# Differential attention: transposing the mixed scores instead of the weights, with one-operand work on GpSimd

**Trace summary.** The page is one execution under the profiler, slowest core; times in us unless marked ns, Lnnn a source line. Parts: engine busy times, 40 slices in busy tenths (PEclk is TensorE's granted clock), DMA queues, the critical chain, the costliest instruction groups (busy, mean ns, idle before and its releaser), DMA issues. The chain is left out here.

```text
span 2994.4 us, 68660 instructions
## 1 busy us (share of the span) xinstructions
PE 2451.9 (82%) x25105; PEld 1642.3 (55%) x25192; DVE 2077.1 (69%) x4873; ACT 1834.4 (61%) x3580; POOL 900.5 (30%) x971
## 2 busy tenths in 40 slices
PE   8888868888888698877677677768999677899998
PEld 4433327543333284444444444446888556788988
DVE  5489886677777467799899999985333245566652
ACT  2588864315445453499899898983222333676778
POOL 2233334111111222455555555530000122232223
PEclk9899988869999798899999999998999777899999
DMA  4533311244432213602220222004000458622210
GB/s 167 145 71 70 70 36 69 91 104 54 57 44 28 73 54 106 127 2 30 30 29 2 30 29 25 6 6 169 1 1 1 69 135 146 137 35 32 34 43 8
DMA packets 282121, 177.09 MB, mean 59 GB/s; under 512 B 204736, under 2 KB 241616, under 8 KB 279760
## 3 DMA queue, kind: packets, MB, share of 16 engines
q1 hardware_dynamic: 272640, 164.54, 26.5%
q10 hardware_dynamic: 9168, 8.41, 1.1%
HBM read 113.84 MB, written 54.66 MB: 56 GB/s over the span
## 5 line engine op out<-in xcount | busy, mean ns | idle before, releaser
L1371 ACT ACTIVATE ad_e<-ps,ad_nm 128x1024 f32<-128x1024 f32 (+7 forms) x512 | 383.7, 756 | 67.8 <-DVE ad_nm L1432 65.1
L1432 DVE TENSOR_REDUCE ad_nm<-ps 128x1 f32<-128x1024 f32 (+7 forms) x512 | 369.2, 748 | 22.9 <-PE ps L1300 21.9
L1405 POOL TENSOR_TENSOR ad_e<-ad_e,ad_c 128x128 f32<-128x128 f32 (+7 forms) x256 | 293.3, 1146 | 16.6 <-DVE ad_rz L1445 10.1
L670 ACT ACTIVATE ab_e<-ps 128x512 f32<-128x512 f32 (+3 forms) x384 | 167.0, 490 | 194.2 <-PE ps L585 193.0
L1298 PE MATMUL ps<-fd_k_st,fd_q_st 96*128 96x512 bf16 (+3 forms) x768 | 212.4, 337 | 58.2 <-ACT ad_e L1371 48.5
L395 PE MATMUL ps<-warm,ident_b 128*128 128x512 bf16 x425 | 138.9, 392 | 116.2 <-ACT ad_prT L1356 114.3
L1456 DVE CUSTOM_DVE_ANT_0 ad_t<-ad_e,ad_rz 128x128 f32<-128x128 f32 (+7 forms) x256 | 223.6, 874 | 4.2 <-ACT ad_pr L1379 2.4
L1398 POOL TENSOR_TENSOR ad_e<-ad_e,later_k 128x128 f32<-128x128 f32 x256 | 118.8, 464 | 341.5 <-ACT ad_e L1371 341.5
L1379 ACT ACTIVATE ad_pr<-ad_t,ad_low 128x128 f32<-128x128 f32 (+7 forms) x256 | 200.2, 782 | 0.0
L1313 PE MATMUL ps<-ident,ad_pr 128*128 128x128 f32 x1152 | 173.6, 279 | 24.6 <-ACT ad_pr L1379 24.6
L1923 POOL TENSOR_TENSOR st_it_low<-st_it,st_it_high 128x256 fp32r<-128x256 f32 x128 | 98.6, 782 | 313.1 <-ACT st_it_high L2186 299.7
(11 more groups left out here) (389 smaller groups left out, 7087.4 us busy)
## 6 DMA issues: line engine op xcount, KB each, us to landing
scr_a<-pa_parts SPq DMA_DIRECT2D x24, 512.0 KB, 2.8
fa_q_st<-scr_a SPq DMA_DIRECT2D x24, 512.0 KB, 8.0
split<-f_split SPq DMA_DIRECT2D x16, 768.0 KB, 3.9
fd_q_st<-scr_d SPq DMA_DIRECT2D x48, 256.0 KB, 8.0
g_w<-split SPq DMA_DIRECT2D x8, 1536.0 KB, 17.8
scr_d<-pd_parts SPq DMA_DIRECT2D x20, 384.0 KB, 2.7
st_w_first<-split ACTq DMA_DIRECT2D x5, 1536.0 KB, 9.1
fa_k_st<-scr_a SPq DMA_DIRECT2D x24, 256.0 KB, 8.6
```

The costliest lines, as they stand in the source:

```text
L670: act.activation(e[:, u % ER, h, lo:QB], m.ps[:, n4(u, h) % 3, lo:QB], ACT.Exp, scale=scale).then_inc(s_read[0], 1)
L1371: act.activation(e[:, u % EB, s, 0:L], src, ACT.Exp, bias=nm[:, u % EB, s:s + 1], accum_out=z[:, u % EB, s:s + 1]).then_inc(exped[s], 1)
L1405: pool.tensor_tensor(e[:, k, 1, 0:L], e[:, k, 1, 0:L], c[:, k:k + 1].to_broadcast([P, L]), ALU.mult).then_inc(mixed, 1)
L1432: dve.tensor_reduce(nm[:, u % EB, s:s + 1], src, AX.X, ALU.max, negate=True).then_inc(maxed[s], 1)
```

**Starting point.**

| | us |
|---|---|
| median of 3 runs | 3005.76 (3003.72 to 3008.8) |
| time of the profiled execution | 2996.74 |
| its span | 2994.4 |
| busy PE / PEld | 2451.9 / 1642.3 |
| busy DVE / ACT / POOL | 2077.1 / 1834.4 / 900.5 |

**Computes.**

```python
qd = q.reshape(b, s, H, 2, D)
kd = k.reshape(b, s, H, 2, D)
energy = jnp.einsum('bqhad,bkhad->bahqk', qd, kd)
causal = jnp.triu(jnp.ones((s, s), dtype=bool), 1)
energy = jnp.where(causal, NEG, energy)
scores = jax.nn.softmax(energy / np.sqrt(D), axis=-1)
...
diff = scores[:, 0] - lam * scores[:, 1]
diff = jnp.where(causal, NEG, diff)
diff = jax.nn.softmax(diff, axis=-1)
att = jnp.einsum('bhqv,bvhd->bqhd', diff, v)
```

**Patch.**

- The mixing operation now takes the row maximum, without the negative sign, and writes to one of four buffers instead of two.
- TensorE transposes the mixed scores `t2`, not their exponentials. Into the same PSUM blocks it then adds a product of a 128 x 128 matrix of -1 and a diagonal matrix of the row maxima, repeated over up to four blocks; this subtracts each query's maximum. ScalarE's exponential reads that from PSUM and writes `prT`. The buffer `pr` and all copies to `prT` are gone.
- GpSimd makes the diagonal matrix (`spread_top`) as a third operation of each unit. Its mask becomes an `affine_select`, its scaling a `tensor_scalar` with one tensor operand, two units after the scores instead of one.
- VectorE computes the coefficients for two units at a time, in three operations.
- TensorE issues one warming matmul before each transposition instead of two. ScalarE's second exponential moves from lag 4 to lag 5.

```diff
@@ -1237,35 +1237,28 @@
     z = ph.sb("z", [P, EB, 2])
     rz = ph.sb("rz", [P, EB, 2])
     c = ph.sb("c", [P, EB])
-    t2 = ph.sb("t2", [P, 2, T])
-    low = ph.sb("low", [P, EB])
+    t2 = ph.sb("t2", [P, 4, T])
+    top = ph.sb("top", [P, EB])
+    minus = ph.sb("minus", [P, P], F32R)
+    top_diag = ph.sb("top_diag", [P, 4, P], F32R)
     rz2 = ph.sb("rz2", [P, HG])
-    pr = ph.sb("pr", [P, 2, T])
     prT = ph.sb("prT", [P, 2 * HG, T])
     outT = ph.sb("outT", [P, P])
     lam_step, v_staged = ph.sem("lam_step"), [ph.sem("v_staged0"), ph.sem("v_staged1")]
     two = lambda name: [ph.sem(name + "0"), ph.sem(name + "1")]
-    scored, maxed, exped, copied = two("scored"), two("maxed"), two("exped"), two("copied")
+    scored, maxed, exped = two("scored"), two("maxed"), two("exped")
     masked = ph.sem("masked")
     inv, coef, mixed, lowered = ph.sem("inv"), ph.sem("coef"), ph.sem("mixed"), ph.sem("lowered")
+    weighted_z, minus_set, top_spread = ph.sem("weighted_z"), ph.sem("minus_set"), ph.sem("top_spread")
     p_done, turned, valued = ph.sem("p_done"), ph.sem("turned"), ph.sem("valued")
     out_copied, returned = ph.sem("out_copied"), ph.sem("returned")
     inv2, scaled, mixable = ph.sem("inv2"), ph.sem("scaled"), ph.sem("mixable")
+    maskable, scalable, spreadable = ph.sem("maskable"), ph.sem("scalable"), ph.sem("spreadable")
     def place(u):
         b, t, h = (u // U) % 2, (u // HG) % BT, u % HG
         return b, h, t, (t + 1) * P
-    def copier(u):
-        return 0 if (u // HG) % BT < 4 and u % 2 == 0 else 1
-    def copies(u, x):
-        return sum(copier(v) == x for v in range(u))
-    COPIES = (copies(2 * U, 0), copies(2 * U, 1))
     def short_second(u):
...
                 return run
             def turn(i, u):
                 b, h, t, L = place(u)
-                for x in range(2):
-                    wait(pe, copied[x], i, COPIES[x], copies(u - short_second(u), x))
-                keep_warm(pe, m, 4 + (u % 2 if t < 4 else 0), 2)
-                wait(pe, p_done, i, PER, u + 1)
+                wait(pe, p_done, i, PER, u - short_second(u))
+                keep_warm(pe, m, 4 + (u % 2 if t < 4 else 0), 1)
+                wait(pe, lowered, i, PER, u + 1)
                 for kb in range(t + 1):
                     bank = 4 + (u % 2 if t < 4 else kb // 4)
-                    last = pe.transpose(m.ps[:, bank, (kb % 4) * P:(kb % 4 + 1) * P],
-                                        pr[:, u % 2, kb * P:(kb + 1) * P], m.ident[:])
+                    pe.matmul(m.ps[:, bank, (kb % 4) * P:(kb % 4 + 1) * P], t2[:, u % 4, kb * P:(kb + 1) * P], m.ident[:],
+                              is_transpose=True, start=(kb % 4 == 0), stop=True, skip_group_check=True)
+                if u == 0 and (not isinstance(i, int) or i == 0):
+                    pe.wait_ge(minus_set, 2)
+                wait(pe, top_spread, i, PER, u + 1)
+                for cc in range(t // 4 + 1):
+                    bank = 4 + (u % 2 if t < 4 else cc)
+                    blocks = min(4, t + 1 - 4 * cc)
+                    last = pe.matmul(m.ps[:, bank, 0:blocks * P].rearrange("p (k q) -> p k q", q=P), minus[:],
+                                     top_diag[:, u % 4, None, :].to_broadcast([P, blocks, P]),
+                                     start=False, stop=True, skip_group_check=True)
                 last.then_inc(turned, 1)
             def value(part):
...
                     if h != HG - 1:
                         return
                     if part == 0:
-                        for x in range(2):
-                            wait(pe, copied[x], i, COPIES[x], copies(u + 1, x))
+                        wait(pe, p_done, i, PER, u + 1)
                         wait(pe, out_copied, i, QUADS, u // HG)
                         if t == 0:
                             pe.wait_ge(v_staged[b], (i + u // PER) * 16 + 16)
...
             pipelined(pe, [(0, score(0)), (5, turn), (0, score(1)), (6, value(0)), (7, value(1)), (8, value(2)),
                            (10, turn_back)], PER, ITERS, lead=14)
-        def copy_turned(e, x):
-            def run(i, u):
-                b, h, t, L = place(u)
-                if copier(u) != x:
-                    return
-                wait(e, turned, i, PER, u + 1)
-                wait(e, valued, i, QUADS, u // HG - 1)
-                src = m.ps[:, 4 + u % 2, 0:L] if t < 4 else m.ps[:, 4:6, :].rearrange("p a n -> p (a n)")[:, 0:L]
-                (e.copy if x else e.tensor_copy)(prT[:, u % (2 * HG), 0:L], src).then_inc(copied[x], 1)
-            return run
         @block.scalar
         def _(act):
             act.wait_ge(lam_step, 2)
...
                 return run
             def softmax(i, u):
                 b, h, t, L = place(u)
-                wait(act, lowered, i, PER, u + 1)
-                wait(act, turned, i, PER, u - 1)
-                act.activation(pr[:, u % 2, 0:L], t2[:, u % 2, 0:L], ACT.Exp, bias=low[:, u % EB:u % EB + 1],
-                               scale=-1.0).then_inc(p_done, 1)
+                wait(act, turned, i, PER, u + 1)
+                wait(act, valued, i, QUADS, u // HG - 1)
+                src = m.ps[:, 4 + u % 2, 0:L] if t < 4 else m.ps[:, 4:6, :].rearrange("p a n -> p (a n)")[:, 0:L]
+                act.activation(prT[:, u % (2 * HG), 0:L], src, ACT.Exp).then_inc(p_done, 1)
             def copy_out(i, u):
                 if u % HG == HG - 1:
...
                     wait(act, returned, i, QUADS, u // HG)
                     act.copy(outT[:], m.ps[:, 6, 0:P]).then_inc(out_copied, 1)
-            pipelined(act, [(0, exps(0)), (4, softmax), (5, copy_turned(act, 1)), (0, exps(1)), (9, copy_out)],
+            pipelined(act, [(0, exps(0)), (5, softmax), (0, exps(1)), (9, copy_out)],
                       PER, ITERS, lead=14)
         @block.gpsimd
         def _(pool):
+            pool.memset(minus[:].bitcast(F32), -1.0).then_inc(minus_set, 1)
+            pool.wait_ge(minus_set, 1)
+            pool.tensor_copy(minus[:], minus[:].bitcast(F32)).then_inc(minus_set, 1)
             def mask(i, u):
                 b, h, t, L = place(u)
                 wait(pool, exped[0], i, PER, u + 1)
                 tile = e[:, u % EB, 0, t * P:L]
-                pool.tensor_tensor(tile, tile, m.later_k[:], ALU.add).then_inc(masked, 1)
+                pool.sem_inc(maskable, 1)
+                pool.affine_select(out=tile, in_=tile, compare_op=ALU.is_ge, fill=NEG, base=0,
+                                   pattern=[[-1, P]], channel_multiplier=1).then_inc(masked, 1)
             def scale_second(i, u):
                 b, h, t, L = place(u)
                 k = u % EB
-                wait(pool, coef, i, 2 * PER, 2 * u + 1)
-                pool.tensor_tensor(e[:, k, 1, 0:L], e[:, k, 1, 0:L], c[:, k:k + 1].to_broadcast([P, L]),
-                                   ALU.mult).then_inc(mixed, 1)
-            pipelined(pool, [(0, mask), (1, scale_second)], PER, ITERS, lead=14)
+                wait(pool, coef, i, PER // 2, u // 2 + 1)
+                pool.sem_inc(scalable, 1)
+                pool.tensor_scalar(e[:, k, 1, 0:L], e[:, k, 1, 0:L], c[:, k:k + 1], 1.0,
+                                   ALU.mult, ALU.mult).then_inc(mixed, 1)
+            def spread_top(i, u):
+                wait(pool, lowered, i, PER, u + 1)
+                wait(pool, turned, i, PER, u - 3)
+                pool.sem_inc(spreadable, 1)
+                pool.tensor_scalar(top_diag[:, u % 4, :], m.ident[:], top[:, u % EB:u % EB + 1], 1.0,
+                                   ALU.mult, ALU.mult).then_inc(top_spread, 1)
+            pipelined(pool, [(4, spread_top), (0, mask), (2, scale_second)], PER, ITERS, lead=14)
         @block.vector
         def _(dve):
...
             def coefficients(i, u):
-                hh = i * HG + (u % HG + HG * (u // PER))
-                k = u % EB
+                if u % 2 == 0:
+                    return
+                hh = i * HG + (u % HG + HG * (u // PER)) - 1
+                k = u % EB - 1
                 wait(dve, exped[0], i, PER, u + 1)
                 wait(dve, exped[1], i, PER, u + 1)
-                dve.reciprocal(rz[:, k, :], z[:, k, :]).then_inc(inv, 1)
-                wait(dve, inv, i, PER, u + 2)
-                dve.scalar_tensor_tensor(c[:, k:k + 1], rz[:, k, 1:2], nlam[:, ds(hh, 1)], z[:, k, 0:1],
-                                         ALU.mult, ALU.mult).then_inc(coef, 1)
-                dve.tensor_scalar(rz[:, k, 0:1], rz[:, k, 0:1], -1.0, None, ALU.mult).then_inc(coef, 1)
+                dve.tensor_tensor(c[:, k:k + 2], z[:, k:k + 2, 0], nlam[:, ds(hh, 2)], ALU.mult).then_inc(weighted_z, 1)
+                dve.reciprocal(rz[:, k:k + 2, :], z[:, k:k + 2, :]).then_inc(inv, 1)
+                wait(dve, weighted_z, i, PER // 2, u // 2 + 1)
+                wait(dve, inv, i, PER // 2, u // 2 + 2)
```

(12 more changed lines are left out.)

**Effect.** The edit saved 1.5% of the run time.

The changed kernel took 2959.74 us (median of 4 runs, 2957.98 to 2962.88), the kernel before 3004.74 us (4 runs, 3002.85 to 3008.8). The ratio is 0.9847, with a 95% interval of 0.9822 to 0.9871: about 45 us less. The profiled execution took 2960.71 us, its span is 2959.0 us.

The account below looks back on a forecast made before the run. The prediction took VectorE to set the pace of differential attention once ScalarE stopped being a limit. VectorE's 84 us of relief less 9 us of new waits gave 3005.8 - 75 = about 2931 us, range 2898 to 2972.

Parts of the forecast that it names:

- GpSimd's one-operand work: GpSimd beside VectorE's mixing over 1024 columns (2.29 us beside GpSimd, 1.28 alone): one-operand work should take back some 10 us.
- Both engines had to be relieved: Rounds with long rows: VectorE and ScalarE both run without a gap, so relief of one alone would be worth little.
- ScalarE's share: ScalarE in differential attention: loses its 138 us of copies, 110 us net after overlap, and stops being a limit.
- VectorE's relief: VectorE in differential attention: sets the pace afterwards and loses 84 us through copies, coefficients and mixing.
- copies (28 us): VectorE's 64 copies of transposed weights: 31 us of busy time go, about 28 us net.
- coefficients (46): VectorE's three small operations: 0.40 us a unit become 0.45 us a pair, so 46 us go over 256 units.
- mixing (10): VectorE's mixing operation: some 10 us taken back through one-operand work on GpSimd.
- price of 1.28 us for 1024 columns: VectorE's mixing operation over 1024 columns: 1.28 us alone, against 2.29 us beside GpSimd.
- The waits given back: Transposition, subtraction and exponential share one pair of PSUM banks in series: new waits give 9 us back.
- the ring through a pair of PSUM banks: Transposition, subtraction and exponential in series on one pair of PSUM banks: the source of the 9 us of new waits.
- the load: TensorE: 384 subtraction matmuls more, 256 warming ones fewer, at most 42 us more, 603 of 775, which still fits.
- way to end slower: GpSimd's third operation or TensorE's longer turn adds 0.2 us to each of 256 units, 3057 us; slower had chance 0.08.

**Why the prediction was right in direction and too high in the gain.**

The forecast was 2931 us (2898 to 2972), faster; the kernel took 2959.7 us against 3004.7, faster by 45 us instead of 75.

Some words first. The stage is differential attention, cut from each profile from VectorE's first product of the lambda vectors to its last write of `y_tok`. It works in 256 units, one head and 128 queries each; rows are 128 columns long in tile 0 and 1024 in tile 7. VectorE mixes the scores of a unit three units after their maxima, and the mixed rows are turned by TensorE two units later still, so tile 7's long rows are mixed and turned while tile 0's short ones are scored. A stage time is that of one profiled execution.

**Main cause of the gain.** The stage shortened from 766.0 to 714.9 us, because ScalarE and VectorE were both relieved, by 124.2 and 86.5 us of busy time, and in the kernel before each of them was at its limit in some part: ScalarE idle for 0.1 us in a round of four units, VectorE for 0.3 to 0.4 us, where tiles 5 to 7 are scored. The largest part is that of the copies of the transposed weights, 192 on ScalarE and 64 on VectorE. With only the work of TensorE and ScalarE changed (scores transposed, maximum subtracted by a matmul, exponential from PSUM, no copies) the kernel took 2978.8 us, ratio 0.9893, and the stage 732.5 us: 33.5 of the 51.1 us. That kernel also lacked VectorE's sign change, 256 operations, and one of two warming matmuls in each unit, so the 33.5 us are not the copies' alone. GpSimd's one-operand work on top brought 11.0 us (stage 721.5), and the coefficients in pairs the last 6.6 us (714.9). The 11.0 and the 6.6 are differences of single profiles; by the times of the whole, 2978.8, 2962.5 and 2959.7 us, the intervals of neighbours overlap.

**Both engines had to be relieved: right as far as it was tried.** The prediction held that relief of one engine alone is worth little in long rows, where neither has a gap. GpSimd's one-operand work alone, put into the kernel before, took 17.5 us of busy time off VectorE, left ScalarE at 690 us, shortened the stage by 3.9 us, and gave a ratio of 0.9989 (0.9970 to 1.0009). With the copies gone too, the same edit was worth 11.0 us of the stage. Relief of ScalarE alone was not tried.

**ScalarE's share: right.** The net relief was put at 110 us; its busy time fell by 124 us, from 690.3 to 566.1, and where it had been idle for 0.1 us a round it now was for 1.8 to 3.0.

**VectorE's relief: right as busy time.** The sum of copies (28 us), coefficients (46) and mixing (10) was 84 us; VectorE's busy time fell by 86.5 us, from 701.5 to 615.0. The coefficients of a pair were put at 0.45 us and took 0.44. Mixing took 15.5 us less instead of 10 (223.6 to 208.1). Its price of 1.28 us for 1024 columns was said to be without GpSimd beside it; in fact GpSimd's mask ran in that stretch, but it had started second and took the delay itself (1.00 us instead of 0.43).

**The waits given back: the step that failed.** The prediction gave 9 us for new waits, all for the pair of PSUM banks. VectorE's idle time rose by 35 us, from 64.5 to 99.9, and 86.5 - 35.4 is the 51.1 us of the stage. A term was missing, and it is the larger one:

- Pairing makes the scaling late. A coefficient now waits for the next unit's sums, GpSimd scales one unit later, and VectorE's mixing has to wait for it. With coefficients for each unit and the scaling one unit earlier, VectorE was busy 32.3 us longer, but its idle time was 74.2 instead of 99.9 us (before mixing 2.0 instead of 36.0), and the stage was only 6.6 us longer. So the pairs account for some 26 of the 35 us. About 32 of the 46 us that the sum took for the coefficients are theirs, and only 6.6 were gained; the rest came from the sign change that fell away. Without the pairs VectorE is idle 9.7 us longer than in the kernel before, close to the 9 us of the prediction; that closeness may be luck, as the 9 was not worked out from rows.
- Where tile 7's rows are turned while short rows are scored, two chains set the pace, both near 2.8 us a unit. One is the ring through a pair of PSUM banks, which the prediction had named: exponential 1.03 us, then a warming matmul, eight transposes and the subtraction, 2.85 us from one exponential to the next in every pass, against 2.57 to 2.76 us from copy to copy before. The other is mixing, mask, scaling, 2.75 us. With the scaling cut to 128 columns the second was gone, and the time stayed (2958.4 us, stage 714.5); the waits moved from mixing to the maxima. Without the subtraction and its diagonal the ring took 2.37 us where it set the pace, and the stage was 5.8 us shorter. Removing both at once was not tried, so what the two chains cost together is open, and so is what the warming matmul costs in the ring: it starts 0.22 us before the transposes.

**GpSimd's one-operand work: right in direction, and more hangs on it.** The prediction took 10 us for it; it was worth 11.0 us of the stage without pairs. But with pairs, putting GpSimd back on two operands cost 58.7 us of the stage, and the kernel took 3016.6 us, slower than at the start (ratio 1.0032, 1.0013 to 1.0052). One part of the change needs the other: the pairing left the scaling one unit of time, and only the short form fits in it.

**TensorE: right in the load.** It was allowed 42 us more and got 21.6 (556.8 to 578.4). With the subtraction left out, 52 us of its work, the stage was only 5.8 us shorter. The prediction's way to end slower was that TensorE's turn or GpSimd's third operation adds 0.2 us to each of 256 units. That did not occur for all of them. At tile 7 alone it did: the ring takes 0.1 to 0.3 us more a unit than before, 0.66 us for the four units, about 5 us in eight passes.

On the contention of GpSimd and VectorE the trace is plain. GpSimd's mask takes 0.29 us, but 1.31 to 1.33 us in the 14 cases where it started just after VectorE had begun to mix 1024 columns, and it ends 0.15 us after the mixing does. A maximum over 1024 columns, which reads PSUM, took 1.22 us with 0.81 us of it beside GpSimd's scaling, as long as the mean of all. The Trainium skill, page "SBUF — State Buffer", section "Who interferes with whom", states that a VectorE instruction with two SBUF inputs contends with a GpSimd instruction that reads SBUF, through a shared port held as an exclusive lock. The trace agrees: mixing reads two tensors from SBUF and delays the mask, and the maximum, with none, is not delayed.

**What to carry to other kernels.**

Add up busy time only for an engine that has no idle time in that round; in rounds where it already waits, find the two or three chains that close there and time one turn of each, because relief of an engine in such a round comes back as waiting. Work done for two units at once saves instructions and delays the first of the two, so count what stands behind it and how many units of lag are left: here 32 us less work bought 26 us more waiting. And where several small edits are made together, ask which needs which: GpSimd's one-operand work was worth 4, 11 or 59 us of the stage, depending on the other two.

**What the runs showed of the hardware.**

- One tensor operand instead of two on GpSimd: scaling 1024 columns took 1.12 us instead of 1.89 (medians of 32), 512 columns 0.69 instead of 1.04. That is (1.12 - 0.69) / 512 = 0.8 ns a column against (1.89 - 1.04) / 512 = 1.7 ns.
- When VectorE mixes two SBUF tensors beside an operation of GpSimd that reads SBUF, the one that comes second waits: the mask took 1.32 us instead of 0.29, and mixing of 1024 columns 2.91 us instead of 1.28 when it started 0.06 us behind the two-operand scaling of 1.89 us.
- ScalarE's exponential of 1024 columns from PSUM took 1.03 us with no sum to take, where the copy of the same size had taken 1.04 us: the exponential in its place costs no more than the copy did.
- Together, the 384 subtraction matmuls of up to 512 columns and the 256 diagonals on GpSimd cost the stage 5.8 us, the difference of two single profiles, though TensorE is busy 52 us longer with them.
